# Message sweeps of a graph network: the first row norm is not divided out before the second product

**Trace summary.** The page is one execution under the profiler, slowest core; times in us unless marked ns, Lnnn a source line. Parts: engine busy times, 40 slices in busy tenths (PEclk is TensorE's granted clock), DMA queues, the critical chain, the costliest instruction groups (busy, mean ns, idle before and its releaser), DMA issues. The chain is left out here.

```text
span 13711.4 us, 359117 instructions
## 1 busy us (share of the span) xinstructions
PE 8298.3 (61%) x118615; PEld 6652.3 (49%) x118616; DVE 6947.7 (51%) x17852; ACT 5881.1 (43%) x15323; POOL 6782.2 (49%) x7062
## 2 busy tenths in 40 slices
PE   4444444444437888677776678765677745545666
PEld 3222232223336666566665666655555533433554
DVE  5444444443342777525665356653488874125331
ACT  1333333334422888526775267752377743004000
POOL 1555555555520777406774067740188822640652
PEclk9999999996559999799997999978999988559665
DMA  8110111108979666395442954437877768669773
GB/s 330 29 30 29 29 30 29 29 27 302 320 191 377 193 192 190 93 357 177 153 153 77 349 182 154 153 80 250 326 225 227 226 241 330 209 189 404 244 241 101
DMA packets 1248124, 2558.79 MB, mean 187 GB/s; under 512 B 291243, under 2 KB 630460, under 8 KB 1229246
## 3 DMA queue, kind: packets, MB, share of 16 engines
q1 hardware_dynamic: 912414, 1397.93, 31.2%
q0 software_dynamic: 232416, 575.55, 14.6%
q10 hardware_dynamic: 103104, 582.79, 10.2%
HBM read 1590.06 MB, written 965.35 MB: 186 GB/s over the span
## 5 line engine op out<-in xcount | busy, mean ns | idle before, releaser
L615 POOL DMA_INDIRECT by_src<-sort_rec,slots x1560 | 1529.6, 981 | 1554.0 <-DVE sort_rec L689 865.3
L1306 POOL DMA_INDIRECT NEAR<-spread_f,gather_ids_l x1368 | 1341.3, 981 | 459.2 <-issue 225.8
L1407 ACT ACTIVATE zr_l<-z_l,stat_l 128x64 f32<-128x64 f32 x5472 | 1373.0, 336 | 0.0
L601 ACT ACTIVATE junk<-bank,minus_one 128x384 bf16<-128x384 f32 (+1 forms) x784 | 496.9, 634 | 1324.4 <-remote 769.3
L1436 PE MATMUL bank<-NEARB,hot_t_l 128*128 x16416 | 785.1, 196 | 338.8 <-DVE z_l L1365 201.6
L735 PE MATMUL bank<-hots_t 104*128 104x128 bf16 (+3 forms) x1568 | 610.4, 464 | 591.9 <-ACT junk L601 453.6
L1436 PEld LDWEIGHTS bank<-NEARB,hot_t_l 128*128 128x128 bf16 x16416 | 658.2, 99 | 535.2 <-issue 480.6
L1315 POOL TENSOR_TENSOR rest_l<-m_l 128x512 f32<-128x512 f32 x684 | 713.4, 1043 | 299.0 <-DVE m_l L1370 254.9
L1448 PE MATMUL bank<-wm_diag,zr_t_l 128*128 128x128 f32 x5472 | 832.4, 298 | 0.0
L1302 POOL COPY gather_ids_l<-run_ids 128x8 int32 (+1 forms) x171 | 32.7, 191 | 1565.9 <-POOLq L72 1563.6
L727 PE MATMUL bank<-hots 128*49 128x49 bf16 x1568 | 147.6, 225 | 1038.6 <-ACT hots_t L584 786.4
(11 more groups left out here) (339 smaller groups left out, 26990.0 us busy)
## 6 DMA issues: line engine op xcount, KB each, us to landing
unit_hot_a<-src_hots_t SPq DMA_DIRECT2D x342, 512.0 KB, 4.9
spread_f<-unit_rows_a ACTq DMA_DIRECT2D x342, 512.0 KB, 6.7
hot_t_l<-dst_hots_t SPq DMA_DIRECT2D x456, 256.0 KB
NEAR<-dst_hots SPq DMA_DIRECT2D x456, 256.0 KB
spread_g<-gate_unit_rows ACTq DMA_DIRECT2D x114, 1024.0 KB, 11.2
spread<-sum_unit_rows ACTq DMA_DIRECT2D x114, 768.0 KB, 9.0
spread<-last_unit_rows ACTq DMA_DIRECT2D x114, 768.0 KB, 8.9
src_hots<-move_hot SPq DMA_DIRECT2D x114, 512.0 KB
```

The source lines that it names most:

```text
L601: act.activation(junk[:, 0:(t + 1) * P], compared(t), ACT.Relu, bias=minus_one[:], accum_out=rank[h % 2][:, 4 * u + t:4 * u + t + 1]).then ...
L615: pool.indirect_dma_start(out=by_src, out_offset=bass.IndirectOffsetOnAxis(ap=slots[h][:, j:j + 1], axis=0), in_=rec[h][:, j, :], in_offse ...
L1306: pool.indirect_dma_start(out=far_in[h % WA][:, g * GT:(g + 1) * GT, :].rearrange("p j f -> p (j f)"), out_offset=None, in_=spread_f, in_o ...
L1407: last = act.activation(zr[h % 2][:, t, :], z[h % 2][:, t, :], ACT.Relu, scale=stat[h % WA][:, 2, t:t + 1])
```

**Timings so far.**

- median of 3 runs: 13719.75 us
- profiled execution, its own time: 13713.16 us
- its span: 13711.4 us
- granted TensorE clock, mean: 0.872
- busy share PE, DVE, ACT, POOL: 61%, 51%, 43%, 49%
- first, second and third message sweep: adds to `z` start: from 4455.0 us to 9099.3 us
- issues of the three bias row transfers (line 508): 582 to 593 ns each, first at 3968.2 us
- the same queue's next issue, the run ids: at 3972.18 us

**Reference program.**

```python
h = jnp.maximum(_layernorm(x, axis=-1), 0.0)
# _L0_gnn_ref, D_HID = 64, EPS = 1e-05
def _ln(x):
    m = jnp.mean(x, axis=-1, keepdims=True)
    v = jnp.mean(jnp.square(x - m), axis=-1, keepdims=True)
    return (x - m) * jax.lax.rsqrt(v + EPS)
def _ffn(x, w, b):
    return jax.nn.relu(_ln(x @ w + b))
for l in range(N_LAYERS):
    m = jnp.concatenate([x[dst], x[src], edge_features], axis=-1)
    m = _ffn(m, msg_w1[l], msg_b1[l])
    m = _ffn(m, msg_w2[l], msg_b2[l])
    agg = jax.ops.segment_sum(m, dst, num_segments=N_NODES)
    h = jnp.concatenate([x, agg], axis=-1)
    x = x + _ffn(h, upd_w[l], upd_b[l])
```

**Modification.** The rows `z` are turned unscaled, and Relu is applied in the eviction. With r the root of the first norm, what the second product then gives is r times what it gave, if the bias too is multiplied by r; so r is split into three bf16 pieces, turned, and used as the weights of the bias product, against a block diagonal matrix of 72 rows that holds the bias pieces. The second root adds EPS * r * r in place of EPS. The block diagonal matrix is made by way of device memory. In each engine's tick the order of the parts is new, and the accumulation comes one tick later.

```diff
@@ block_weights
-            for q in range(3):
-                sp.dma_start(b2rows[q:q + 1, :, :], b2pieces[:, q, :, :]).then_inc(blocks_in, 16)
+            row = LAYERS * 8 * D
+            whole = b2_block[0:9 * 8 * row].rearrange("(k n) -> k n", k=9 * 8)
+            b2rows_flat = b2rows[:].rearrange("k l n -> k (l n)")
+            sp.dma_start(whole, b2rows_flat).then_inc(block_out, 16)
+            sp.wait_ge(block_out, 16)
+            for c in range(3):
+                for q in range(3):
+                    at = (3 * c + q) * 8 * row
+                    diagonal = b2_block[at:at + 8 * (row + D)].rearrange("(a t n) -> a t n", a=1, t=8)[:, :, 0:row]
+                    for l in range(LAYERS):
+                        sp.dma_start(diagonal[:, :, l * 8 * D:l * 8 * D + D],
+                                     b2pieces[:, c, l, :].rearrange("a (t f) -> a t f", t=8)).then_inc(block_out, 16)
+            sp.wait_ge(block_out, 16 * (9 * LAYERS + 1))
+            sp.dma_start(b2rows_flat, whole).then_inc(blocks_in, 16)
@@ gpsimd: piece2 part(8) -> part(9), rest part(7) -> part(8)
@@ vector, in the order of the new tick
+                        if p := part(8):
+                            dve.wait_ge(s["root2"], n)
+                            dve.reciprocal(stat[h % WA][:, 5, :], stat[h % WA][:, 4, :]).then_inc(s["rec2"], 1)
                         if p := part(5):
-                            dve.wait_ge(s["root1"], n)
-                            dve.reciprocal(stat[h % WA][:, 2, :], stat[h % WA][:, 1, :]).then_inc(s["rec1"], 1)
+                            dve.wait_ge(s["size0"], n)
+                            dve.tensor_tensor(size_left[:], stat[h % WA][:, 1, :], sizes[h % 2][:, 0, 0, :],
+                                              ALU.subtract).then_inc(s["size_left"], 1)
+                        if p := part(8):
+                            dve.wait_ge(s["rec2"], n)
+                            dve.scalar_tensor_tensor(out=m[h % WA][:], ...).then_inc(s["message"], 1)
+                        if p := part(5):
+                            dve.wait_ge(s["size_left"], n)
+                            dve.tensor_copy(sizes[h % 2][:, :, 1, :], size_left[:]...).then_inc(s["size1"], 1)
...
+                        if p := part(5):
+                            dve.wait_ge(s["size1"], n)
+                            dve.tensor_tensor(sizes[h % 2][:, :, 2, :], left, done, ALU.subtract).then_inc(s["size2"], 1)
...
+                        if p := part(7):
+                            dve.wait_ge(s["sum2"], n)
+                            dve.scalar_tensor_tensor(out=stat[h % WA][:, 2, :], in0=stat[h % WA][:, 0, :], scalar=EPS,
+                                                     in1=stat[h % WA][:, 3, :], op0=ALU.mult,
+                                                     op1=ALU.add).then_inc(s["floor2"], 1)
...
-                            at_least(dve, s["relu"], n - 2)
+                            at_least(dve, s["z_turned"], n - 2)
+                            at_least(dve, s["square1"], n - 2)
@@ scalar: after the square of v
+                        if p := part(6):
+                            act.wait_ge(s["size_turned"], n)
+                            act.activation(sizes_t[h % 2][:], BS, ACT.Copy).then_inc(s["size_t"], 1)
+                        if p := part(4):
+                            act.wait_ge(s["z"], n)
+                            act.activation(zz[:], z[h % 2][:], ACT.Square).then_inc(s["square1"], 1)
+                        if p := part(5):
+                            act.wait_ge(s["z_turned"], n)
+                            act.activation(flat(zr_t[h % 2]), BR[:], ACT.Relu).then_inc(s["relu_t"], 1)
...
-                        if p := part(5):
-                            act.wait_ge(s["rec1"], n)
-                            at_least(act, s["relu_turned"], n - 2)
-                            for t in range(2 * GT):
-                                last = act.activation(zr[h % 2][:, t, :], z[h % 2][:, t, :], ACT.Relu,
-                                                      scale=stat[h % WA][:, 2, t:t + 1])
...
+                            act.activation(sizes[h % 2][:, :, 0, :], stat[h % WA][:, 1, :]..., ACT.Copy).then_inc(s["size0"], 1)
@@ tensor: accumulation part(8) -> part(9); then the turn of z; then
+                        if p := part(5):
+                            pe.wait_ge(s["size2"], n)
+                            pe.transpose(BS, sizes[h % 2][:].rearrange("p c q t -> p (c q t)"), ident_b[:]).then_inc(
+                                s["size_turned"], 1)
+                        if p := part(6):
+                            pe.wait_ge(s["relu_t"], n)
+                            pe.wait_ge(s["size_t"], n)
-                            pe.matmul(bank[:], lhsT=ones_b[0:3, :], rhs=b2rows[:, l, :], start=True, stop=False,
+                            pe.matmul(bank[:], lhsT=sizes_t[h % 2][:], rhs=b2rows[:, l, :], start=True, stop=False,
```

More of the change, by code:

```diff
@@ L89, in build @@
         spread = dram("spread", [NRUN, GT * 3 * D], BF16)
+        b2_block = dram("b2_block", [9 * 8 * LAYERS * 8 * D + 8 * D], BF16)
         base_row = [dram(f"base_row{k}", [1, 4 * P]) for k in range(2)]
@@ L126, in build @@
         bmean = sb("bmean", [P, 3 * LAYERS])
-        b2rows = sb("b2rows", [3, LAYERS, 8 * D], BF16)
-        ones_b = sb("ones_b", [3, P], BF16)
+        b2rows = sb("b2rows", [9 * 8, LAYERS, 8 * D], BF16)
         eps = sb("eps", [P, 1])
+        eps_eps = sb("eps_eps", [P, 1])
         stage = sb("stage", [P, WC, P])
@@ L235, in build @@
         blocks_in = sem("blocks_in")
+        block_out = sem("block_out")
         keys_in = sem("keys_in")
@@ L287, in _ @@
                 pool.memset(eps[:], EPS).then_inc(zeroed, 1)
-                pool.memset(ones_b[:], 1.0).then_inc(zeroed, 1)
+                pool.memset(eps_eps[:], EPS * EPS).then_inc(zeroed, 1)
+                pool.memset(b2rows[:], 0.0).then_inc(zeroed, 1)
                 pool.wait_ge(consts_ready, 4)
-                pool.wait_ge(zeroed, 8)
+                pool.wait_ge(zeroed, 9)
             @block.sync
@@ L330, in _ @@
                 load(c2r[:], spread(c2))
-                sp.wait_ge(zeroed, 8)
+                sp.wait_ge(zeroed, 9)
                 load_late(X[:, 0:NW - 1, :], x[0:(NW - 1) * P, :].rearrange("(w p) f -> p w f", p=P))
@@ L506, in block_weights @@
             sp.wait_ge(centred, 2)
-            for q in range(3):
-                sp.dma_start(b2rows[q:q + 1, :, :], b2pieces[:, q, :, :]).then_inc(blocks_in, 16)
-            sp.wait_ge(blocks_in, 16 * (10 * LAYERS + 13))
+            row = LAYERS * 8 * D
[12 more added lines that the diff above has]
+            sp.dma_start(b2rows_flat, whole).then_inc(blocks_in, 16)
+            sp.wait_ge(blocks_in, 16 * (10 * LAYERS + 11))
         sort_stack = ExitStack()
@@ L1230, in mpnn_pass @@
             zz, = lb("zz", [P, 2 * GT, D])
-            zr = lb("zr", [P, 2 * GT, D], F32, 2)
             zr_t = lb("zr_t", [P, GT, P], F32, 2)
+            sizes = lb("sizes", [P, 3, 3, 2 * GT], BF16, 2)
+            size_left, = lb("size_left", [P, 2 * GT])
+            sizes_t = lb("sizes_t", [9 * 2 * GT, P], BF16, 2)
             vv, = lb("vv", [P, 2 * GT, D])
@@ L1238, in mpnn_pass @@
             s = {n: sem(f"{n}_l{l}") for n in (
-                "key", "hot", "turned", "hot_t", "near", "z", "square1", "sum1", "root1", "rec1", "relu", "relu_turned",
-                "relu_t", "v_ps", "square2", "sum2", "root2", "rec2", "message", "rest", "piece2", "acc_ps", "acc_first",
-                "acc_added", "ids")}
+                "key", "hot", "turned", "hot_t", "near", "z", "square1", "sum1", "root1", "size0", "size_left", "size1",
+                "size2", "size_turned", "size_t", "z_turned", "relu_t", "v_ps", "square2", "sum2", "floor2", "root2", "rec2",
+                "message", "rest", "piece2", "acc_ps", "acc_first", "acc_added", "ids")}
             rec_in = [sem(f"rec_in{h}_l{l}") for h in range(WB8)]
@@ L1249, in mpnn_pass @@
             BO, BH, BR, BV, BA = bank_bf, banks[0], banks[1], banks[2:4], banks[4:6]
+            BS = banks[6][:].bitcast(BF16)[0:9 * 2 * GT, 0:P]
             hots = dst_hots.rearrange("(p g) s -> p g s", p=P)
@@ L1291, in tick @@
                     def tick(part):
-                        if p := part(8):
+                        if p := part(9):
                             h, st, n, nth = p
@@ L1310, in tick @@
                                 ).then_inc(far_ready[h % WA], 16)
-                        if p := part(7):
+                        if p := part(8):
                             h, st, n, nth = p
@@ L1319, in _ @@
                         pool.wait_ge(ids_in, 16)
-                    rolling(pool, steps, WB8, 8, tick)
+                    rolling(pool, steps, WB8, 9, tick)
                 @block.vector
@@ L1324, in tick @@
                     def tick(part):
+                        if p := part(8):
```

(87 more changed lines are left out.)

**Predicted.** The prediction took a ring through ScalarE's eight scaled Relu to bound the second sweep, then GpSimd's queue, and VectorE's work to set the first sweep's step. 13720 - 114 - 34 + 22 + 10 = about 13605 us, range 13510 to 13725.

**Outcome.** The edit cost 3.7% of the run time.

The kernel takes 14197.69 us after the change (median of eight runs, 14164.19 to 14259.52) against 13713.61 us before on the same chips: a ratio of 1.0366, 95% interval 1.0346 to 1.0386. It is 484 us slower; the forecast was 13605 us.

What follows compares the result with a forecast made beforehand.

Steps and rivals of the forecast that it cites:

- What bounds before: Second sweep, 5.13 us a step: no engine full; a ring through ScalarE, eight scaled Relu (2.0 us) ahead of the second root.
- the gain in the second and third sweep: Second and third sweep: a step falls from 5.13 to 4.88 us, 0.25 us over 456 steps, a gain of 114 us.
- the next limit: Second and third sweep after the change: GpSimd's own queue binds at 4.79 us a step, TensorE just under it.
- the 236.5 us that VectorE was idle before the second reciprocal: Second sweep before the change: VectorE waits 1.2 us a step for ScalarE's second root, making the message late.
- new operations that were priced at 0.2 us each: VectorE in the first sweep: three more small operations net, one taking 0.2 us, raise its 4.13 us a step to 4.7.
- the step that failed: First sweep: 4.7 us of VectorE work, 5.0 with the gap, 5.17 with handoffs, against 5.32 before; gain 34 us.
- The way to a slower kernel that the prediction named: VectorE's longer chain makes the first sweep's step 5.5 us (+41); TensorE's window loads hold the others at 5.13; about 13790 us.
- The preparation: Before the first sweep: the bias block's 24 more small transfers at 0.62 us, two trips through memory, cost about 22 us.
- The one more step of lag in each sweep: All three sweeps: one more step of lag in each, a cost of 10 us.

**Why the prediction was wrong.**

The cause of the slowdown is a ring of waits in the first message sweep. The change put TensorE's second product at the end of its tick and, in ScalarE's tick, the eviction of the turned one-hot matrices behind three more operations than before. That eviction exists in the first sweep alone. TensorE cannot begin its tick without it, and ScalarE cannot begin its own without the product, so five ScalarE operations (2.7 us) and TensorE's whole tick (4 us) run one after the other: 6.8 us a step at the full clock, 7.7 in the mean, against 5.3 before. The sweep grew from 1203.6 to 1754.3 us, while the other two fell by 46.0 and 42.0. With the eviction moved to the head of ScalarE's tick, and the building of the one-hot matrices to the head of VectorE's, the kernel took 13762 us in place of 14198, and this sweep 1298 us.

Point by point:

- **What bounds before, and the gain in the second and third sweep: right in size within a quarter, not in the next limit.** The prediction took ScalarE's eight scaled Relu as what makes the message late, and said that without them a step falls from 5.13 to 4.88 us, 114 us in two sweeps. Measured are 88 us: the step is 1117.0/227 = 4.92 and 1118.7/227 = 4.93 us. The waits agree: GpSimd's wait for the message fell from 61.9 us in 1000 of the second sweep to 2.6 in 1000 of the third. One row was read too far: of the 236.5 us that VectorE was idle before the second reciprocal the prediction put all on ScalarE's root, the row itself 106.1, with no releaser named for 130.4. No run took the Relu out alone, so that they were the cause is argued. The prediction set GpSimd as the next limit; it is busy 814 of 1000 us there, but VectorE is busy 900, since new operations that were priced at 0.2 us each take up to 1.03 us in the mean.
- **The first sweep: the step that failed.** The prediction forecast a step of 5.17 us and a gain of 34 us. It added VectorE's busy time of a step, three small operations, one gap and the handoffs, and had no term for a wait between ScalarE and TensorE. The step took 7.7 us and the sweep 551 us more. The sum of an engine's work bounds a step only if no wait runs through two engines' ticks and back. The row that would have shown the danger was not used: before the change TensorE already waited for this eviction, 49.7 us in 172 waits of a 1000 us stretch (4600 to 5600 us), and the diff moved the eviction from second to fifth place and the product from second to last. Reading the order in ScalarE's and TensorE's ticks against each other, with the waits between them, shows that ScalarE's five operations and TensorE's tick can no longer overlap; it was not done. VectorE's work was too small in the sum as well: 4.7 us a step, where it measured 5.41 (941.66/174) once the ring was opened. The unused row, from the kernel before (who waited, for whom, us in total, times, longest):

```profile
PE bank L1436 <- ACT hot_t_l L1391: 49.7, 172, 1.4
```

- **The way to a slower kernel that the prediction named: wrong in kind.** It was VectorE's longer chain of small operations, with +41 us in the first sweep and a total of 13790. With the three operations on the row size left out the first sweep still took 1774 us.
- **The preparation: right for the bias block.** 22 us were estimated for it. From the first block transfer to the issue behind the last one it took 23.1 us before and 44.1 after, 21 more. The sweep starts 35.5 us later; the other 14.6 us were lost ahead of this block, from a cause that stays open. The one more step of lag in each sweep, put at 10 us, shows as 5 us between the sweeps.
- **The clock: a cost with no term in the sum.** From 4600 to 6200 us, 99 of 206 steps have a granted clock of 1.00 (2.4 GHz throughout) and take 6.8 us in the median; 106 have about 0.80, a mix of 2.4 and 1.2 GHz, and take 8.4. That adds 0.9 us in the mean, by estimate some 200 of the 551 us. From 4600 to 5600 us the granted clock was 0.99 before the change and 0.89 after it. TensorE waits in every step of the ring; why the clock falls in only half of them stays open.

The first explanation made from the two traces was itself incomplete. It saw only the way product, square, eviction, destination matmuls. With the eviction put back to its old place behind the square of v the kernel took 14465 us, 268 more than the changed one. There is a second way, from the square of v and the square of z through VectorE's sum to its one-hot matrices, for which TensorE's turn waits ahead of the same product. The move did not shorten that one, and the granted clock in this sweep was 0.69 in place of 0.89; TensorE was busy 6.2 us a step in place of 4.7. With the product put back to second place in TensorE's tick it took 14334 us, since other evictions ahead of the late one wait for the last transposes of TensorE's tick. And the kernel before with the eviction alone moved behind the scaled Relu took 14814 us. Each single repair that was run left a wait around the engines; moving only the one-hot matrices first gave 14229 us. Not run was the eviction at the very head of ScalarE's tick alone, so how much of the repair needs VectorE's move is not shown. As far as these runs show, what counts is not the place of the product, which was last in the good run too, but that nothing which waits for TensorE's last parts stands ahead of what TensorE's first parts wait for.

What is left over with both moved, 41 us or +0.28% against the kernel before, agrees with the parts in one profiled run: 38.0 us later start, 94.4 us more in the first sweep, 46.6 and 43.1 us less in the others, together +43 us. The 94 us we put down to VectorE, which is busy 942 of 1000 us there; no run tested it.

**What to carry to other kernels.**

In a pipeline of in-order engines, list for each engine the parts of its tick in order, and mark which wait for work of the same tick and which for the tick before; then follow the waits around. A part moved down is not free just because its engine has time: if another engine's first part waits for it, everything ahead of it joins the ring. A part that runs in one stage only (here the first sweep) needs its own check, because the other stages will look well.

**What the runs showed of the hardware.**

A VectorE operation on 8 elements a partition took 0.29 us in the mean in one sweep (0.16 in the median) and 1.03 us in another. It is the new floor of the second norm (line 1390), with both inputs in SBUF. First the changed kernel's first sweep, 4600 to 5600 us, then its third, 8600 to 9600 us:

```profile
L1390 DVE SCALAR_TENSOR_TENSOR stat_l<-stat_l 128x8 f32<-128x8 f32 x129 | 38.0, 294 | 0.0
```

```profile
L1390 DVE SCALAR_TENSOR_TENSOR stat_l<-stat_l 128x8 f32<-128x8 f32 x203 | 208.6, 1027 | 0.0
```

In the timeline of the third sweep it ends, to 0.03 us, with a GpSimd operation that began ahead of it:

```profile
9004.59 0.92 DVE L1390 SCALAR_TENSOR_TENSOR stat_l<-stat_l 128x8 f32<-128x8 f32 x1
```

```profile
9004.43 1.05 POOL L1333 TENSOR_TENSOR rest_l<-m_l 128x512 f32<-128x512 f32 x1
```

The adds to `z` and the message, with one input in PSUM, and the sums took 0.68 to 0.69 us in the mean in both stretches. So in these traces a small operation with two SBUF inputs can take as long as the rest of a GpSimd operation of 1.04 us, and sometimes longer: the longest in the third sweep was 1.64 us. With the eviction first in ScalarE's tick and the one-hot matrices first in VectorE's, it is the last size piece that grows, to 954 ns in the mean for 24 elements. The Trainium skill, SBUF — State Buffer, in its section Who interferes with whom, states that a VectorE instruction with two SBUF inputs contends with a GpSimd instruction that reads SBUF. The trace agrees, with 0.92 us for an operation that takes 0.16 us in the first sweep's median. This was seen in traces and not tested by a run of its own.
